# Eight-head attention with weights and values split into two float32r halves, its normalised input by DMA, and layer norms in rings of four

## What was changed

Layer norm: four buffers in place of two in every stage, one step after another instead of two and two. The square root and VectorE's reciprocal become a logarithm and an exponential on ScalarE. The one ahead of the eight-head attention writes its output to DRAM and no longer to a tile; the attention loads it chunk by chunk, and the tile of the normalised input is freed for that time.

Attention: exponentials are written rounded to float32r (`P_hi`) and a second time in full; the difference is `P_lo`. GpSimd subtracts for even pairs, VectorE for odd ones, where the full exponentials lie in the scores' own PSUM banks. The values are split the same way by GpSimd, both halves side by side in 66 columns of weights. A key tile takes two float32r matmuls (`e_high`, `e_low`) in place of one float32 matmul.

```diff
-def layer_norm(k, tag, eps_value):
...
+def layer_norm(k, tag, eps_value, keep=True):
+    nc, X, ps = k.nc, k.X, k.ps
+    N = k.normed() if keep else None
+    RING, GROUPS = 4, NCH // 4
...
         sem = lambda n, credit=0: k.sem(f"{tag}_{n}", credit)
...
-        two = lambda n, credit=0: [sem(f"{n}{i}", credit) for i in range(2)]
...
+                def step(t, s, tail):
+                    pe.wait_ge(squared.s, t + 1)
+                    pe.wait_ge(inverted.s, inverted.at(t - RING + 1))
+                    nc.tensor.matmul(ps[:, VAR_BANK + s, 0:CH], k.mean_mat[:], sq[:, s, :], start=True, stop=True).then_inc(var_done.s, 1)
+                    if not tail or s + 3 < RING:
+                        mean(t + 3, (s + 3) % RING)
...
-                    for s in range(2):
-                        act.wait_ge(var_done[s].s, var_done[s].at(i + 1))
-                        act.wait_ge(inverted[s].s, inverted[s].at(i))
-                        nc.scalar.activation(std[:, s, :], ps[:, 2 + s, 0:CH], ACT.Sqrt, bias=eps[:]).then_inc(std_ready[s].s, 1)
...
+                def step(t, s, tail):
+                    act.wait_ge(var_done.s, var_done.at(t + 1))
+                    act.wait_ge(done.s, done.at(t - RING + 1))
+                    nc.scalar.activation(rstd[:, s, :], ps[:, VAR_BANK + s, 0:CH], ACT.Ln, bias=eps[:]).then_inc(logged.s, 1)
+                    if not tail or s + 1 < RING:
+                        square(t + 1, (s + 1) % RING)
+                    act.wait_ge(logged.s, t + 1)
+                    nc.scalar.activation(rstd[:, s, :], rstd[:, s, :], ACT.Exp, scale=-0.5).then_inc(inverted.s, 1)
...
-                        nc.vector.reciprocal(std[:, s, :], std[:, s, :]).then_inc(inverted[s].s, 1)
...
+                def centre(t, s):
+                    dve.wait_ge(mean_done.s, t + 1)
+                    dve.wait_ge(done.s, done.at(t - RING + 1))
+                    nc.vector.tensor_tensor(xc[:, s, :], X[:, chunk(t)], ps[:, s, 0:CH], ALU.subtract).then_inc(centred.s, 1)
...
+                def step(t, s, tail):
+                    if not tail or s + 2 < RING:
+                        centre(t + 2, (s + 2) % RING)
+                    dve.wait_ge(inverted.s, inverted.at(t + 1))
...
+                    nc.vector.tensor_tensor(dst, xc[:, s, :], rstd[:, s, :], ALU.mult).then_inc(done.s, 1)
...
-    VC = 32
+    LOW = 32
+    VC = 66
...
+        V, Vh = sb("V", [TILE, TPB, H, D]), sb("Vh", [TILE, 2, TPB, VC], F32R)
...
-        PT = sb("PT", [TILE, 2, 2, CH])
...
+        P_hi, P_lo = sb("P_hi", [TILE, 2, 2, CH], F32R), sb("P_lo", [TILE, 2, 2, CH], F32R)
+        P_all = sb("P_all", [TILE, 2, CH])
...
+                sp.dma_start(ncs[:], k.n_rows[0]).then_inc(ncs_in.s, 16)
+                with sp.Fori(1, NCH) as i:
+                    sp.wait_ge(tok_done.s, i)
+                    sp.dma_start(ncs[:], k.n_rows[ds(i, 1)].rearrange("a c t -> (a c) t")).then_inc(ncs_in.s, 16)
...
+                            values = V[:, 0:(I + 1) * TPC, ds(h, 1), :].rearrange("p t a d -> p (t a) d")
+                            high, low = Vh[:, s, 0:(I + 1) * TPC, 0:D], Vh[:, s, 0:(I + 1) * TPC, LOW:LOW + D]
+                            g.tensor_copy(high, values).then_inc(vh_rounded.s, 1)
+                            pool.wait_ge(vh_rounded.s, it * H + h + 1)
+                            pool.sem_inc(passed.s, 1)
+                            g.tensor_tensor(low, values, high.bitcast(F32), ALU.subtract).then_inc(vh_ready.s, 1)
...
+                        def lows(h, pairs):
+                            for e in pairs:
+                                w = CH if e < 2 * I + 1 or I == 0 else CH // 2
+                                pool.wait_ge(all_sbuf.s, all_sbuf.at(half0(b, I, h) + e // 2 + 1))
+                                pool.wait_ge(low_used.s, low_used.at(pair0(b, I, h) + e - 1))
+                                g.tensor_tensor(P_lo[:, 0, :, 0:w], P_all[:, :, 0:w], P_hi[:, 0, :, 0:w].bitcast(F32),
+                                                ALU.subtract).then_inc(low_pool.s, 1)
...
+                        def low_of_odd(h, e):
+                            w = CH if e < 2 * I + 1 or I == 0 else CH // 2
+                            dve.wait_ge(all_psum.s, half0(b, I, h) + e // 2 + 1)
+                            dve.wait_ge(low_used.s, low_used.at(pair0(b, I, h) + e - 1))
+                            v.tensor_tensor(P_lo[:, 1, :, 0:w], ps[0:TILE, 5:7, 0:w], P_hi[:, 1, :, 0:w].bitcast(F32),
+                                            ALU.subtract).then_inc(low_dve.s, 1)
...
+                            for e in range(1, 2 * (I + 1) + 1):
+                                if hm is not None:
+                                    reduces(hm, units=(2 * e - 2, 2 * e - 1))
+                                if e % 2 == 0:
+                                    low_of_odd(h, e - 1)
                             if hm is not None:
-                                reduces(hm)
...
                         def exponentials(h, e):
-                            n = pair0(b, I, h) + e
+                            n, half = pair0(b, I, h) + e, half0(b, I, h) + e // 2
                             w = CH if e < 2 * I + 1 or I == 0 else CH // 2
+                            low = low_dve if e % 2 else low_pool
                             act.wait_ge(st_done.s, n + 1)
-                            act.wait_ge(pv_done.s, pv_done.at(n - 1))
+                            act.wait_ge(hi_used.s, hi_used.at(n - 1))
+                            act.wait_ge(low.s, low.at(half))
                             bank = 3 + 2 * (e % 2)
-                            nc.scalar.activation(PT[:, e % 2, :, 0:w], ps[0:TILE, bank:bank + 2, 0:w], ACT.Exp,
-                                                 scale=D ** -0.5).then_inc(p_ready.s, 1)
+                            scores = ps[0:TILE, bank:bank + 2, 0:w]
+                            nc.scalar.activation(P_hi[:, e % 2, :, 0:w], scores, ACT.Exp, scale=D ** -0.5).then_inc(p_ready.s, 1)
+                            if e % 2 == 0:
+                                nc.scalar.activation(P_all[:, :, 0:w], scores, ACT.Exp, scale=D ** -0.5).then_inc(all_sbuf.s, 1)
+                            else:
+                                act.wait_ge(p_ready.s, p_ready.at(n + 1))
+                                nc.scalar.activation(scores, scores, ACT.Exp, scale=D ** -0.5).then_inc(all_psum.s, 1)
...
-                            pe.wait_ge(p_ready.s, p_ready.at(pair0(b, I, h) + e - 1))
+                            if e % 2:
+                                pe.wait_ge(low_dve.s, low_dve.at(half0(b, I, h) + e // 2))
+                            else:
+                                pe.wait_ge(all_sbuf.s, all_sbuf.at(half0(b, I, h) + e // 2))
...
-                        def e_values(h, e, s):
+                        def e_values(h, e, s, P, used):
+                            q0 = CH // 2 if e == 2 * I + 1 and I > 0 else 0
+                            for t in range(2):
+                                kt = 2 * e + t
+                                c0 = TILE * max(kt - 4 * I, 0) if I > 0 else 0
+                                ins = nc.tensor.matmul(ps[0:VC, 7, c0:CH], Vh[:, s, kt, :], P[:, e % 2, t, c0 - q0:CH - q0],
+                                                       start=(kt == 0 and P is P_hi), stop=(kt >= 4 * I and P is P_lo),
+                                                       skip_group_check=True)
+                            ins.then_inc(used.s, 1)
+                        def e_high(h, e, s):
                             pe.wait_ge(p_ready.s, p_ready.at(pair0(b, I, h) + e + 1))
                             if e == 0:
                                 pe.wait_ge(vh_ready.s, it * H + h + 1)
                                 pe.wait_ge(oh_ready.s, oh_ready.at(it * H + h))
-                            q0 = CH // 2 if e == 2 * I + 1 and I > 0 else 0
-                            for t in range(2):
-                                kt = 2 * e + t
-                                c0 = TILE * max(kt - 4 * I, 0) if I > 0 else 0
-                                col = VC * (kt % 4)
-                                ins = nc.tensor.matmul(ps[col:col + VC, 7, c0:CH], Vh[:, s, kt, :], PT[:, e % 2, t, c0 - q0:CH - q0],
-                                                       start=(kt < 4), stop=(kt >= 4 * I), skip_group_check=True)
-                            ins.then_inc(pv_done.s, 1)
+                            e_values(h, e, s, P_hi, hi_used)
+                        def e_low(h, e, s):
+                            low = low_dve if e % 2 else low_pool
+                            pe.wait_ge(low.s, low.at(half0(b, I, h) + e // 2 + 1))
+                            e_values(h, e, s, P_lo, low_used)
...
-                                e_values(h, e - 1, s)
+                                e_high(h, e - 1, s)
+                                if e > 1:
+                                    e_low(h, e - 2, s)
```

(107 more changed lines are left out.)

64 lines of the change are left out of this document (36 added, 28 removed).

## The computation

```python
def _ln_t(v, eps=1e-5):
    m = jnp.mean(v, axis=-1, keepdims=True)
    s = jnp.var(v, axis=-1, keepdims=True)
    return (v - m) / jnp.sqrt(s + eps)

def _L3_attn_ref(x, w_attn, w_proj):
    ...
    qkv = x @ w_attn
    q, k, v = jnp.split(qkv, 3, axis=-1)   # then 8 heads of 16
    att = jnp.einsum('bqhd,bkhd->bhqk', q, k) * scale
    att = jnp.where(causal[None, None, :, :], att, -jnp.inf)
    att = jax.nn.softmax(att, axis=-1)
    out = jnp.einsum('bhqk,bkhd->bqhd', att, v).reshape(Bt, Tt, Ct)
    return out @ w_proj
    ...
t = t + _L2_attn_ref(_ln_t(t), ...)
t = t + _L2_ffn_ref(_ln_t(t), ...)
t = t + _L3_attn_ref(_ln_t(t), ...)
t = t + _L3_ffn_ref(_ln_t(t), ...)
```

## Baseline

| | us |
|---|---|
| time, median of 3 runs (18608.31 to 18631.58) | 18628.59 |
| the profiled execution, its time | 18625.2 |
| the profiled execution, its span | 18623.3 |
| TensorE matmuls busy over the span | 13254.3 (71%) |
| VectorE busy | 10639.5 (57%) |
| ScalarE busy | 7207.1 (39%) |
| GpSimd busy | 5645.7 (30%) |

### Its profile

One profiled execution on the slowest core, in us unless ns is written; L12 is line 12 of the kernel. 1 busy time (PEld: TensorE's weight loads), 2 busy tenths in 40 slices (PEclk: granted clock), 3 DMA queues, 4 the chain that ended last, 5 costly groups with the idle time before them and its releaser, 6 DMA issues. The chain is left out here.

```text
span 18623.3 us, 261818 instructions
## 1 busy us (share of the span) xinstructions
PE 13254.3 (71%) x73520; PEld 6602.3 (35%) x73520; DVE 10639.5 (57%) x16227; ACT 7207.1 (39%) x14411; POOL 5645.7 (30%) x3906
## 2 busy tenths in 40 slices
PE   6777576667757765776588775898988988844444
PEld 4454233223323332333266422333333333323323
DVE  3333788788878887888654535565555555510000
ACT  2333444344434443444333303443443434422222
POOL 0000688578848884888100000000000000000000
PEclk8888788888878887888799877888888888855555
DMA  0000233223313331333000000000000000000000
GB/s 17 0 0 0 66 83 84 52 76 82 83 44 84 84 82 44 84 83 82 18 1 1 1 1 1 1 0 1 0 1 1 1 1 1 0 2 2 2 2 15
DMA packets 409144, 549.92 MB, mean 30 GB/s; under 512 B 48849, under 2 KB 407641, under 8 KB 408154
## 3 DMA queue, kind: packets, MB, share of 16 engines
q1 hardware_dynamic: 408250, 538.80, 11.4%
HBM read 525.78 MB, written 12.85 MB: 29 GB/s over the span
## 5 line engine op out<-in xcount | busy, mean ns | idle before, releaser
L1926 POOL TENSOR_TENSOR l_hC<-l_G,l_Cs 128x784 f32<-128x784 f32 x2048 | 3618.1, 1772 | 934.2 <-DVE l_G L2032 726.8
L1667 PE MATMUL ps<-l_hC,ident 128*128 128x392 f32 x8192 | 3565.4, 575 | 389.7 <-POOL l_hC L1926 388.6
L2032 DVE TENSOR_TENSOR_SCAN l_G<-ps,l_G 128x786 f32<-128x786 f32 x2048 | 3618.3, 1782 | 3.9
L1806 ACT ACTIVATE ps<-l_dt,l_A 128x392 f32<-128x392 f32 x4096 | 2248.2, 580 | 2982.4 <-DVE l_G L2032 2965.6
L930 DVE TENSOR_REDUCE a_maxes<-ps 112x1 f32<-112x448 f32 (+3 forms) x3584 | 1950.6, 578 | 1008.9 <-PE ps L1057 672.0
L1667 PEld LDWEIGHTS ps<-l_hC,ident 128*128 128x128 f32 x8192 | 1722.1, 220 | 1568.8 <-POOL l_hC L1926 572.5
L1003 ACT ACTIVATE a_PT<-ps 112x896 f32<-112x896 f32 (+1 forms) x1792 | 1569.3, 877 | 1772.4 <-PE ps L1080 1347.6
L2012 DVE TENSOR_TENSOR l_G<-l_dtu,ps 128x784 f32<-128x784 f32 x1536 | 1463.4, 953 | 945.7 <-POOL l_dtu L1899 786.2
L1421 PE MATMUL ps<-rnn_y,rnn_v 128*32 128x4 f32 x25088 | 907.6, 205 | 1198.0 <-ACT rnn_y L1400 1156.7
L1103 PE MATMUL ps<-a_PT,a_Vh 112*32 112x448 f32 (+3 forms) x7168 | 1679.0, 541 | 1.6
L1644 PE MATMUL ps<-l_bc,l_spread_dt 96*128 96x392 bf16 x1536 | 569.6, 371 | 1423.0 <-DVE l_G L2012 1404.6
(11 more groups left out here) (317 smaller groups left out, 18056.4 us busy)
## 6 DMA issues: line engine op xcount, KB each, us to landing
l_Cs<-l_bc_rows SPq DMA_DIRECT2D x2048, 196.0 KB, 3.0
l_Bs<-l_bc_rows SPq DMA_DIRECT2D x512, 196.0 KB, 3.2
ld_xin<-in_x_dram SPq DMA_DIRECT2D x28, 224.0 KB, 2.7
l_bc_rows<-l_projs SPq DMA_DIRECT2D x128, 49.0 KB, 2.8
out_dram<-st_out SPq DMA_DIRECT2D x28, 224.0 KB, 2.5
a_bias<-in_rpb_laid_dram SPq DMA_DIRECT2D x1, 868.0 KB, 5.6
a_masks<-in_causal_masks_dram SPq DMA_DIRECT2D x1, 784.0 KB
l_spread_dt<-in_spread_bc_dram SPq DMA_DIRECT2D x1, 768.0 KB
```

The source lines that it names most:

```text
L1667: nc.tensor.matmul(ps[:, Y_BANK + ct, 0:CS], k.ident[:], hC[:, n % HCS, ct, :], start=(n == 0), stop=(n == NS - 1)).then_inc(y_done.s, 1)
L1806: ins = nc.scalar.activation(cts(a_buf(n % 2))[:, ct, :], dt[:, p, ct, :], ACT.Exp, scale=A[:, kk, ct, n:n + 1])
L1926: nc.gpsimd.tensor_tensor(hC[:, n % HCS], cts(G[:, n]), Cs[:, n % CSS, :].unsqueeze(1).to_broadcast([C, CT, CS]), ALU.mult).then_inc(hc_re ...
L2032: v.tensor_tensor_scan(run(G[:, n], kk), run(a_buf(n % 2), kk), run(G[:, n], kk), 0.0, ALU.mult, ALU.add).then_inc(scan_done.s, 1)
```

## On the chip

The kernel now needs 11.6% more time.

The changed kernel takes 20773.40 us (median of 4 runs, 20748.92 to 20800.19), the kernel before 18622.07 us (4 runs, 18608.31 to 18631.58): a ratio of 1.1156, 95% interval 1.1137 to 1.1176. The profiled execution has a span of 20756.8 us, 2133.5 us over that of before. Two kinds of phase moved, one each way: the layer norms became shorter and the eight-head attention longer.

A forecast was written before the change was run, and what follows sets the result against it. The prediction took the attention's chain from odd scores to odd scores, through TensorE's matmuls and VectorE's reduce and subtract, as the bound. 18625 + 1250 (attention) - 350 (layer norms) gave about 19500 us, range 18600 to 20200.

The forecast's parts named there:

- the side: Whole kernel: slower, chance 0.77, against faster 0.2 and within 0.2% 0.03.
- The chain: Eight-head attention: odd scores wait for VectorE's subtract, behind a reduce whose scores TensorE issues after the even pair's matmuls.
- Its length: Eight-head attention, odd scores to odd scores: 4.95 us where two pairs took 3.54 to 3.7.
- the longer end of each head: Eight-head attention: some 150 us added for the longer tail of 224 heads.
- Float32r matmuls at the price of bfloat16 ones: Attention's value matmuls: estimated to stream like bfloat16; four a pair, 0.76 us for 0.95, little saved.
- ScalarE's doubled exponentials: Attention: four exponentials, 3.7 us, fit under the chain; they bind in the last two heads, losing about 1.1 us.
- Layer norms: Four layer norms: TensorE's 73 us becomes their bound, 85 to 90 us each, 90 saved each, 350 in all.
- The strongest way to faster: Attention: VectorE's work overlaps TensorE's, period ScalarE's 3.7 us, no loss; layer norms give 18280 us; faster 0.2.

## Afterwards

### Why the prediction had the side right and the size wrong

**The main cause, outright.** The changed kernel is slower because, in the eight-head attention, the scores of each odd pair wait for VectorE's subtract, which stands in VectorE's queue behind a reduce that waits for TensorE's own later matmuls; and because the idle stretch that this leaves in every turn takes TensorE's clock down. With nothing but that subtract moved ahead of the two reduces, the kernel took 19162.48 us in place of 20773.40, the granted clock in the attention rose from 0.66 to 0.78, and the attention took 1568 us less, of the 2578 us that the new form had cost it. With GpSimd's subtract for the even pairs cut to a quarter as well, another 437 us came back.

**The chain: right.** The prediction named this chain link by link, from TensorE's matmuls through the reduce and the subtract to the next odd scores. The trace shows those links, with TensorE idle 1153.9 us for that subtract, and the reordered kernel shows that they were the cause.

**Its length: the step that failed.** The prediction put a turn, from the scores of one odd pair to the next, at 4.95 us, where two pairs had taken 3.54 to 3.7: fourteen matmuls at 0.19 us each, 2.66 us, then a reduce, a subtract, semaphores and the next scores. So it lost 1.3 us in a turn and 1250 us in all. Measured were 6.66 us in one of the trace's shorter turns and 7.10 in the median, and the attention lost 2567 us. The mis-sized term is the matmuls: 0.19 us is their price at the upper clock level, 2.4 GHz, and the prediction used it for all of them although its own chain left TensorE idle for more than a third of each turn. In that turn of 6.66 us the clock goes to its lower level, 1.2 GHz, after the idle 1.8 us: two scores matmuls take 0.58 us just after the wait and 0.95 us 1.7 us later, and the last eight matmuls of the chain take 3.18 us, 0.40 each. That is 1.7 us more than the prediction's price for these eight, nearly all that separates 6.66 from 4.95. The chain contains those matmuls, so the lower clock lengthens it. With four matmuls that compute nothing put into each wait, and the order as it was, the clock stood at 0.82, the kernel took 19998.02 us and the median turn 5.21 us, near the predicted length. TensorE's busy time in the attention grew by 1247 us, from 4124 to 5371, at the same product with the clock: that is about the size of the miss, 2567 less 1250. The 150 us that the prediction set aside for the longer end of each head were not measured by themselves.

**Float32r matmuls at the price of bfloat16 ones: right.** In the changed kernel two of 448 columns take 0.57 us at the upper level, as two bfloat16 ones take 0.54. The prediction saw 0.76 us for 0.95 in a pair, but it compared a time without latency with one that includes it. Two passes with both value halves side by side cost TensorE about as much as one float32 matmul spread over four column groups: busy time times clock in the attention is 3545 for 3547, and with VectorE's subtract moved ahead 3481, with GpSimd's cut as well 3414, at most 4% less. So the change had little TensorE work to win here and only added links. The old form was already cheap: its float32 matmuls of two key tiles took 0.95 us together, while in the layer norm of the changed kernel a single one over the whole array, in two records, takes about as long:

```profile
11032.48 0.91 PE L608 MATMUL ps<-X,mean_mat 128*128 x2
```

That the column groups give this factor of two, and not the narrower weights by themselves, no run here separates. The Trainium skill's "FP8 and Floating Point Precision", section "TensorE Precision Notes", counts four passes for a true float32 matmul, where the new form makes two; the nearly equal products agree with it if the column groups of the old form had won about that factor of two.

**ScalarE's doubled exponentials: right for most heads, wrong for the last two.** The prediction let them fit under the chain where there are maxima, and bind at 3.7 us in the two heads of a step that have none. With 731 us of exponentials left out the kernel took 20765.81 us, the same as 20773.40 within 0.1%. In the last two heads it is GpSimd's 2.08 us subtract, between an even pair's exponentials and the next, that binds: the median turn there is 4.00 us with those exponentials and without them, and 3.73 us with GpSimd's subtract cut to a quarter. The prediction did not have that loop. Its price there, 1.1 us lost in a turn, was near the measured 1.2 (2.81 to 4.00) by luck, from another cause.

**Layer norms: right, a little small.** The forecast was a gain of 90 us for each, 350 in all, with TensorE's 73 us as the new bound. Measured were 462 us with the new layer norms alone (18171.22 beside 18632.88), since a layer norm went from 177 to 68 us. The 73 us were TensorE at a granted clock of 0.66; in a ring of four without the reciprocal it works steadily, the clock is 0.94, and the same work takes 51 us. It is the same term as in the attention, the clock, missed in the other direction.

**The strongest way to faster** that the prediction named was that VectorE's work would hide, the period be ScalarE's 3.7 us, and the attention stand still. In the changed kernel the period was never that. With the subtract moved it was GpSimd's loop of 4.0 us. With GpSimd's subtract cut as well it did come down to 3.73 to 3.82 us, and the attention still took 5355 us against 4782: the doubled exponentials alone would have kept it from standing still, since the heads without maxima had taken 2.81 us for a turn.

### What to carry to other kernels

Where a change makes TensorE wait in every turn, price the turn's matmuls at the clock they will have, not at the one in the old rows: the idle stretch and the slower matmuls are paid together. In a queue that works in order, put the operation that frees a bank ahead of those that feed a later head; look for what the operation ahead of it waits for, since that may be the engine that is waiting. Before splitting a float32 matmul into cheaper passes, compare busy time times clock of both forms, and check whether the old form already fills the array with column groups: here there was hardly any TensorE time to win, and there were only links to add.

### What the runs showed of the hardware

VectorE's smallest operations became slow beside GpSimd's long one. The negation of four maxima took 196 ns on average in the kernel before. The same tile's line in the attention of the changed kernel (minimum, median, maximum in ns), and then in the kernel whose GpSimd subtract is cut from 2.08 us to 0.66 us:

```profile
L1027 DVE TENSOR_SCALAR a_nmax<-a_nmax x224: 170/1108/1974, 11127.3 to 18367.3; 112x4 f32<-112x4 f32 x112
```

```profile
L1028 DVE TENSOR_SCALAR a_nmax<-a_nmax x224: 169/170/558, 11131.9 to 18273.3; 112x4 f32<-112x4 f32 x112
```

The longest wait follows the length of GpSimd's operation (1974 ns beside 2.08 us, 558 beside 0.66), and the reduces of 622 ns, which read PSUM, did not change. With VectorE's subtract moved ahead of the reduces and GpSimd's left long, the slow ones were the next two operations: the rounding of those four numbers to bfloat16 (804 ns on average, 177 in the kernel before) and the subtract of one SBUF tile from another (772 ns, 166 before). On average the negation took 901 ns in the changed kernel, so about 0.7 us was lost per head, 158 us over 224 heads if all of it were on the path; cutting GpSimd's subtract gave 111 us in the changed kernel, the shorter turns of the last two heads among them. The Trainium skill, "SBUF — State Buffer", section "Who interferes with whom", says that VectorE in a mode with two ports, which a `tensor_scalar` like this negation can enter, contends with GpSimd for a shared pair of ports, that whoever issues first has it for the whole instruction and that the other fully blocks; a longest time of 1974 ns beside an operation of 2.08 us agrees.

TensorE's clock moved both ways in one change: from 0.86 to 0.66 in the attention, where idle stretches of up to 1.8 us came into the turns, and from 0.66 to 0.94 in the layer norm, where TensorE's idle time fell from 104 to 17 us.
